# Expert down weights in 128 + 48 partitions instead of 2 x 88, in a decoder layer with 64 routed experts

## What was changed

An expert's 176 rows of down weights (256 numbers each) were laid as two halves of 88 rows side by side in 88 partitions, so that one transfer brought 88 packets of 2048 bytes. Now rows 0 to 127 lie in 128 partitions of one tile and rows 128 to 175 in 48 partitions of another. The weights in HBM keep their old layout, so three transfers of 88, 40 and 48 packets of 1024 bytes bring them, and `w_ld` counts four transfers for each expert instead of two. The hidden columns are transposed as 128 + 48, and the copy out of PSUM takes all 128 partitions.

```diff
-        wd = sb("wd", [IH, RING, 2, C])
+        wda = sb("wda", [P, RING, C])
+        wdb = sb("wdb", [IB, RING, C])
...
-        hT = [sb(f"hT{u}", [IH, 2, P]) for u in range(2)]
+        hT = [sb(f"hT{u}", [P, 2, P]) for u in range(2)]
...
+        DOWN = ((wda, 0, 0, 0, IH), (wda, IH, 1, 0, P - IH), (wdb, 0, 1, P - IH, IB))
+        WL = 16 * (1 + len(DOWN))
...
-            sp.dma_start(wd[:], a_in["wd"][0:RING].rearrange("e p k c -> p e k c")).then_inc(w_ld, 16)
+            for dst, p0, half, src0, many in DOWN:
+                sp.dma_start(dst[p0:p0 + many], a_in["wd"][0:RING, src0:src0 + many, half, :].rearrange("e p c -> p e c")).then_inc(w_ld, 16)
...
-                    sp.wait_ge(w_ld, e0 * 32)
+                    sp.wait_ge(w_ld, e0 * WL)
...
-                        sp.dma_start(wd[:, place, :, :].rearrange("p o k c -> p (o k) c"),
-                                     a_in["wd"][bass.ds(e, 1)].rearrange("o p k c -> p (o k) c")).then_inc(w_ld, 16)
+                        for dst, p0, half, src0, many in DOWN:
+                            sp.dma_start(dst[p0:p0 + many, place, :].rearrange("p o c -> p (o c)"),
+                                         a_in["wd"][bass.ds(e, 1), src0:src0 + many, half, :].rearrange("o p c -> p (o c)")).then_inc(w_ld, 16)
...
-                        last = tr(bank[4 + u % 2][0:IH, i * P:(i + 1) * P], hh[u % 2][:, i * IH:(i + 1) * IH], ident[:])
+                        w = (P, IB)[i]
+                        last = tr(bank[4 + u % 2][0:w, i * P:(i + 1) * P], hh[u % 2][:, i * P:i * P + w], ident[:])
...
-                        last = mm(bank[6 + u % 2][:, 0:C], hT[u % 2][:, i, :], wd[:, place[u], i, :].rearrange("p o c -> p (o c)"),
+                        last = mm(bank[6 + u % 2][:, 0:C], hT[u % 2][0:(P, IB)[i], i, :], (wda, wdb)[i][:, place[u], :].rearrange("p o c -> p (o c)"),
...
-                    v.tensor_copy(hT[u % 2][:], bank[4 + u % 2][0:IH, 0:2 * P].rearrange("p (i t) -> p i t", i=2)).then_inc(me["dv_hT"][u], 1)
+                    v.tensor_copy(hT[u % 2][:], bank[4 + u % 2][:, 0:2 * P].rearrange("p (i t) -> p i t", i=2)).then_inc(me["dv_hT"][u], 1)
```

More of the change, by code:

```diff
@@ L52 @@
 IH = I_R // 2
+IB = I_R - P
 ROUTED_SCALE = 2.5
@@ L434, in _ @@
             keys(B - 1)
-            sp.sem_inc(w_ld, 32 * (RING - 1))
+            sp.sem_inc(w_ld, WL * (RING - 1))
             sp.wait_ge(sm["ac_x1"], n(B - 1, 1, 1))
@@ L898, in places @@
                 return [bass.ds(value(pe, r, E - 1) & (RING - 1), 1) for r in row]
-            pe.wait_ge(w_ld, 32 * RING)
+            pe.wait_ge(w_ld, WL * RING)
             place = places(step_row(pe, "first", 0, UB)[1::2])
@@ L912, in _ @@
                 transpose_hidden((2, 3), q)
-                pe.wait_ge(w_ld, (value(pe, row[QW + 2 * UB + 2], E) & (2 * E - 1)) * 32)
+                pe.wait_ge(w_ld, (value(pe, row[QW + 2 * UB + 2], E) & (2 * E - 1)) * WL)
                 gate_up((0, 1), q + 1, after)
```

## The program it belongs to

```python
# x: (4, 512, 256); after two attentions with layer norms, the feed-forward part:
def _mlp(x, gw, uw, dw):
    return jax.nn.silu(x @ gw.T) * (x @ uw.T) @ dw.T
rw = _route(x, gate_w, gate_bias)          # 8 of 64 experts for each of 2048 tokens
expert_out = jax.vmap(lambda gw_, uw_, dw_: _mlp(x, gw_, uw_, dw_))(Wg, Wu, Wd)   # hidden width 176
routed = jnp.einsum('eth,te->th', expert_out, rw)
out = routed + _mlp(x, Sg, Su, Sd)         # then the residual and a layer norm
```

## Baseline

| what | before |
|---|---|
| median of 3 runs | 1041.43 us (1038.8 to 1043.21) |
| span of the profiled execution | 1039.4 us |
| PE busy, whole span | 844.0 us (81%) |
| 650 to 750 us, inside the loop: PE busy | 86.97 us of 100 |
| the same: POOL, ACT, DVE busy | 51.64, 36.29, 34.73 us |
| the same: DMA share, granted clock | 0.81, 1.00 |
| chain that ended last, whole span | PE 42%, issue 17%, DMA 15%, POOL 13%, DVE 10% |
| one down-weight load issued on SyncE | 371 ns (median of 48) |
| first 16 experts' down weights issued | 6.011 us, at 376.3 us of the span |

### One profiled run, no edit

The page is one execution under the profiler, slowest core; times in us unless marked ns, Lnnn a source line. Parts: engine busy times, 40 slices in busy tenths (PEclk is TensorE's granted clock), DMA queues, the critical chain, the costliest instruction groups (busy, mean ns, idle before and its releaser), DMA issues.

```text
span 1039.4 us, 17074 instructions
## 1 busy us (share of the span) xinstructions
PE 844.0 (81%) x3667; PEld 580.2 (56%) x3668; DVE 518.7 (50%) x2601; ACT 296.4 (29%) x763; POOL 534.7 (51%) x511
## 2 busy tenths in 40 slices
PE   5869898989995986877388888888889888888870
PEld 2544485547653853554266666666566665666650
DVE  1246967796679678766033333333333333333325
ACT  2222132113211210111133333333333333333333
POOL 1430273767377838537435555555545555555543
PEclk9979999998898998777699999999999999999995
DMA  9459330422032158203446678878868787668557
GB/s 241 130 159 268 121 89 13 168 76 81 20 135 89 46 202 269 102 13 124 125 79 115 136 177 187 183 168 187 180 128 189 158 173 174 128 135 173 97 97 242
DMA packets 105375, 145.05 MB, mean 140 GB/s; under 512 B 14160, under 2 KB 84793, under 8 KB 105145
## 3 DMA queue, kind: packets, MB, share of 16 engines
q1 hardware_dynamic: 73817, 98.16, 32.2%
q0 software_dynamic: 30944, 45.96, 23.9%
q10 hardware_dynamic: 576, 0.52, 0.2%
HBM read 81.84 MB, written 62.76 MB: 139 GB/s over the span
## 4 chain that ended last, share of the span: by engine, by line
PE 42%; issue 17%; DMA 15%; POOL 13%; DVE 10%; ACT 1%; SPq 1%; DVEq 0%; POOLq 0%; ACTq 0%
DMA acc<-ye,tw 13%; PE bank L876 12%; PE bank L893 8%; POOL expert_rows L1710 8%; PE bank L673 5%; PE bank L558 3%; PE bank L869 2%; PE bank L884 2%; DVE p L1255 2%; POOL acc L1757 2%; POOL p L1701 2%; PE bank L665 2%; PE bank L615 1%; PE bank L700 1%; DMA xg<-expert_rows 1%
## 5 line engine op out<-in xcount | busy, mean ns | idle before, releaser
L1757 POOL DMA_INDIRECT acc<-ye,tw x164 | 254.9, 1555 | 248.6 <-ACT ye L1136 118.6
L876 PE MATMUL bank<-wgu,xgT 128*128 x664 | 219.2, 474 | 57.5 <-issue 56.9
L876 PEld LDWEIGHTS bank<-wgu,xgT 128*128 128x128 f32 x664 | 121.4, 193 | 124.8 <-issue 73.4
L1710 POOL DMA_INDIRECT expert_rows<-stg,slot x128 | 125.7, 982 | 99.8 <-DVE slot L1372 61.5
L893 PE MATMUL bank<-wd,hT 88*128 x656 | 155.3, 379 | 0.0
L893 PEld LDWEIGHTS bank<-wd,hT 88*128 88x128 f32 x656 | 118.0, 190 | 12.9
L1129 ACT ACTIVATE sg<-bank 128x176 f32<-128x176 f32 x166 | 52.6, 317 | 246.8 <-PE bank L876 246.8
L1560 DVE COPY hT<-bank 88x256 f32<-88x256 f32 x166 | 62.5, 415 | 114.1 <-PE bank L884 114.0
L1255 DVE CUSTOM_DVE_ANT_0 p<-bank,dj 128x128 f32<-128x128 f32 x512 | 109.8, 287 | 7.3 <-PE bank L644 4.8
L1136 ACT ACTIVATE ye<-bank,tw 128x256 f32<-128x256 f32 x164 | 77.7, 474 | 67.2 <-PE bank L893 67.2
L1557 DVE TENSOR_TENSOR hh<-sg,bank 128x176 f32<-128x176 f32 x166 | 53.5, 337 | 58.7 <-ACT sg L1129 58.2
(11 more groups left out here) (232 smaller groups left out, 1113.2 us busy)
## 6 DMA issues: line engine op xcount, KB each, us to landing
xg<-expert_rows SPq DMA_DIRECT2D x170, 160.5 KB, 2.8
wgu<-in_wgu SPq DMA_DIRECT2D x48, 352.0 KB
expert_rows<-pad SPq DMA_DIRECT2D x1, 10272.0 KB, 44.8
wd<-in_wd SPq DMA_DIRECT2D x48, 176.0 KB
wgu<-in_wgu SPq DMA_DIRECT2D x1, 5632.0 KB
key_table<-kcs SPq DMA_DIRECT2D x12, 256.0 KB
wd<-in_wd SPq DMA_DIRECT2D x1, 2816.0 KB
acc<-ye,tw POOLq DMA_INDIRECT x164, 4.1
```

The lines of the kernel that those rows point to most:

```text
L876: last = mm(bank[u % 2][:, 0:2 * I_R], xgT[u][:, k, :], wgu[:, place[u], k, :].rearrange("p o i -> p (o i)"), start=(k == 0), stop=(k == K ...
L1710: g.indirect_dma_start(rows, bass.IndirectOffsetOnAxis(ap=slot[:, t, i:i + 1], axis=0), stg[:, t, :], None).then_inc(disp, 16)
L1757: g.indirect_dma_start(acc[u % 2], bass.IndirectOffsetOnAxis(ap=tw[u][:, 0:1].bitcast(I32), axis=0), ye[u][:], None, compute_op=ALU.add).t ...
```

## Timing with the edit

The kernel now needs 3.4% more time.

The kernel became slower: 1078.32 us (median of 4, 1071.36 to 1083.3) against 1042.32 us (median of 4, 1038.8 to 1046.04) before. The ratio is 1.0339, with a 95% interval of 1.0282 to 1.0396, some 35 us. The profiled executions span 1081.4 us after and 1039.4 us before.

What follows compares the result with a forecast made beforehand. Two nearly equal chains, TensorE's work and GpSimd's adding stores, were taken to set the loop's pace, with DMA able to lengthen the second. 1041.4 us plus 2.5 (2 stores, 0.5 SyncE) gave about 1044 us, range 1036 to 1053.

Steps and rivals of the forecast that it cites:

- On the compute side I expect nothing: Loop over expert blocks: down product stays two 256-column matmuls, 379 ns each; transposes keep their number and 128 columns; 0 us.
- The term for the transfers: Loop's DMA side: 4224 added packets, mostly hidden behind TensorE, lengthen stores by 2 us; SyncE's added issues cost 0.5 us.
- the slack ahead of the row loads: SyncE's two added transfers per expert precede row loads; only 3.2 us of TensorE's weight loads waited, so they have slack.
- The copy out of PSUM: Copy of the hidden columns: stays 256 elements deep at 415 ns, with more partitions beside one another.
- The first 16 experts' loads: Ahead of the loop: these transfers are issued long before the loop needs them, so no cost was counted.
- The way to a faster kernel that was named: GpSimd's stores: better-spread pieces land sooner, saving a tenth of 69.7 us waiting, 1034 us; over 0.5% faster had chance 0.12.

## Afterwards

### Why the prediction was wrong

The time was forecast at 1044 us with a range of 1036 to 1053 us; it was 1078.32 us.

**The step that failed** is "On the compute side I expect nothing": two down matmuls of the same 256 columns were taken to cost 379 ns an instruction whether their depth was 88 + 88 or 128 + 48; they took 411 ns (128 rows) and 435 ns (48 rows). The main cause of the measured loss is that very depth. Each time TensorE goes from a matmul over 128 rows to one over 48, or back, it loads no weights for 0.33 us, four times for each pair of blocks. With the second down matmul of the kernel before cut to 48 rows (40 of the 176 hidden numbers left out) and nothing else changed, the time rose to 1076.46 us (ratio 1.0348, 1.0308 to 1.0389). With the second matmul of the changed kernel padded to 128 rows it fell to 1046.12 us (1.0053, 1.0021 to 1.0086). With 72 rows instead of 48 the kernel before took 1045.93 us (1.0054, 1.0015 to 1.0093), without the gaps.

"TensorEngine Tiling (Array Packing)" of the Trainium skill says in Key Properties that changing the tiling mode drains TensorE, and under When to Use Tiling ties 2x row tiling to a contraction of at most 64. The traces agree in that 72 rows beside 88 show no gap and 48 do; the gap is 0.33 us. No run here tried a depth between 48 and 72, or read the mode itself.

**The sum.** From the first down matmul of a pair to the transposes behind takes 2.41 us instead of 1.73; over 82 pairs that is +56 us. The loop grew by only 512.3 - 479.7 = 32.6 us (first to last down matmul, in the profiled executions). Part came back where nobody looked: before, TensorE stood idle 55.2 us at the heads of the turns of the loop, now 22.7 us, which gives back 32 us. Part was added by the clock: granted 0.98 of 2.4 GHz over 512 us instead of 1.00 is an estimate of +10 us. 56 - 32 + 10 = 34 us. The profiled execution after is 42 us longer than the one before; the other 10 us lie ahead of the first down matmul (at 536.9 us against 527.0), where the granted clock was 0.87 instead of 0.89; their cause stays open.

**The clock** was in no term of the forecast, and it limits what fewer steps return. With the order of the down matmuls changed so that there are two steps for each pair of blocks instead of four, the pair takes 2.02 us (+24 us in all), yet the kernel still took 1070.23 us. Two things in its trace took the gain back. TensorE's idle time at the heads of the turns rose from 22.7 to 38.9 us, so that it gives back 16 us and not 32. And the granted clock of the loop fell to 0.96: twelve gate and up products began at 1.2 GHz, behind 1.0 to 1.5 us of idle time, and took 4.32 us instead of 2.53 to 2.63, some 20 us together. 24 - 16 + 20 = 28 us; from the first to the last down matmul its loop took 27.4 us more than the loop before (507.1 against 479.7 us). The kernel before has idle times as long (1.34 and 1.40 us) at full clock, and the kernel with 72 rows had three such slow products without any gap. So the falls were more frequent with the gaps but do not need them; why the clock falls at one of these places and not at another was not isolated.

**The term for the transfers had the right sign and was mis-sized, by the wrong path.** 2.5 us were counted, 2 of them for slower stores and 0.5 for SyncE. Alone the transfers cost about 7 us (1047.27 against 1039.92 us; ratio 1.0072, 1.0047 to 1.0096). The stores landed in 4.2 us as before, and the queue's share rose only from 38.7 to 39.3%. It was SyncE: each added issue took about the 0.5 us that were counted (2.61 us an expert instead of 1.54), but in turns with three experts this used up the slack ahead of the row loads, and TensorE's weight loads waited 13.1 us for rows instead of 3.2 (between 560 and 1020 us). The slack had been judged by the total of the waits and not by the fullest turn.

**What held.** The copy out of PSUM does not feel 128 partitions instead of 88 (420 ns against 415). The first 16 experts' loads, on which SyncE now spends 25 us instead of 6, are not on the path: with these loads and the grouped order the first down matmul began at 523.6 us, in the kernel before at 527.0 us. The way to a faster kernel that was named, stores landing sooner, was seen nowhere: their median was 4.1 to 4.5 us in every trace, 4.2 us before.

### What to carry to other kernels

Before splitting a contraction unevenly, look at the smaller piece: two equal pieces of 88 rows cost less here than 128 + 48, and a short piece padded with zeros to the depth of its neighbours cost no more than they did (382 ns an instruction against 384). Where a short piece is needed, keep its matmuls together, so that there are few steps between depths; here that shortened the down product, but little of it reached the time of the kernel. When a load is cut into more transfers, check the issuing engine in its busiest turn, not on average.

### What the runs showed of the hardware

- A step between matmuls over 128 (or 88) rows and 48 rows leaves the weight loads idle 0.33 us; between 88 and 72 rows, or between 128 and 88, it does not. Over four steps the down product of a pair grew by 0.68 us, 0.17 us a step. Within a run of 48-row matmuls there is no gap.
- Narrowing the output of the transposes from 128 to 48 columns showed no gap: in the changed kernel's loop the 166 loads of 48 columns have 0.0 us of idle time ahead of them.
- TensorE's idle time at the head of a loop is no fixed cost: with a slower body it shrank from 55.2 to 22.7 us, and with half of the stalls taken out it was 38.9 us.
- Stalls in a loop that ran at the full clock went along with a lower granted clock, 0.96 to 0.98. With half of the stalls taken out the median fell by only some 8 us (1078.32 to 1070.23 us, with ranges that overlap).
